# Eight-core attention and ternary feed-forward: the order of sums, readings and waits around tile pairs

**Profiler page.** One profiled execution on the slowest core, in us unless ns is written; L12 is line 12 of the kernel. 1 busy time (PEld: TensorE's weight loads), 2 busy tenths in 40 slices (PEclk: granted clock), 3 DMA queues, 4 the chain that ended last, 5 costly groups with the idle time before them and its releaser, 6 DMA issues.

```text
span 1643.6 us, 25834 instructions; the slowest of 8 cores (1638.7 to 1643.6 us)
## 1 busy us (share of the span) xinstructions
PE 1544.0 (94%) x8036; PEld 738.6 (45%) x8036; DVE 966.3 (59%) x2056; ACT 669.7 (41%) x1125; POOL 189.2 (12%) x301
## 2 busy tenths in 40 slices
PE   6878999999999999789999999999999999999995
PEld 3434454545445444334444444444444444444442
DVE  1323244453435544577776866877776787787752
ACT  1246554545424324334443344434444434444421
POOL 3111100010000001001111110111111111010101
PEclk9989999999999999999999999999999999999997
DMA  9946465766326559213222231331322223131101
GB/s 149 205 148 173 147 188 179 212 199 199 103 81 198 158 180 282 90 39 78 65 80 62 65 103 40 87 81 39 103 65 82 61 65 103 39 103 40 38 15 52
DMA packets 59462, 180.53 MB, mean 110 GB/s; under 512 B 6976, under 2 KB 15168, under 8 KB 59328
## 3 DMA queue, kind: packets, MB, share of 16 engines
q0 software_dynamic: 33552, 111.69, 26.3%
q1 hardware_dynamic: 21168, 50.41, 10.5%
q10 hardware_dynamic: 4608, 16.78, 2.5%
HBM read 147.39 MB, written 41.94 MB: 115 GB/s over the span
## 4 chain that ended last, share of the span: by engine, by line
PE 73%; DVE 10%; issue 7%; DMA 6%; ACT 2%; POOL 1%; DVEq 1%; ACTq 0%; POOLq 0%
PE bank L1421 19%; PE pav L1449 14%; PE pav L1360 13%; PE bank L1332 12%; PE pav L1461 5%; PE bank L1316 5%; DMA big<-enc 3%; DMA med<-w1t 3%; DVE stats L998 2%; PE bank L1390 2%; PE bank L1293 2%; DVE med L942 1%; PE bank L1413 1%; DVE stats L972 1%; DVE big L1120 1%
## 5 line engine op out<-in xcount | busy, mean ns | idle before, releaser
L1421 PE MATMUL bank<-big,med 128*128 128x512 fp8e4 x2048 | 476.8, 381 | 0.0
L807 ACT ACTIVATE big<-bank,stats 128x512 f32<-128x512 f32 x256 | 174.0, 691 | 365.1 <-PE bank L1421 350.1
L1421 PEld LDWEIGHTS bank<-big,med 128*128 128x128 bf16 x2048 | 194.6, 98 | 216.2 <-issue 18.9
L1332 PE MATMUL bank<-big,med 128*128 128x512 bf16 (+3 forms) x1152 | 251.5, 364 | 1.4 <-DVE med L880 1.4
L1360 PE MATMUL pav<-big,med 128*128 128x512 bf16 x1056 | 233.1, 379 | 0.8 <-ACT med L714 0.8
L998 DVE TENSOR_REDUCE stats<-big 128x1 f32<-128x512 f32 x256 | 170.1, 683 | 92.4 <-ACT big L807 75.4
L1449 PE MATMUL pav<-big 128*128 128x512 fp8e4 x832 | 189.0, 384 | 26.9 <-DVE big L1125 26.9
L727 ACT CAST med<-bank 128x1024 bf16<-128x1024 int8 x160 | 161.3, 1010 | 17.3 <-PE bank L1390 16.8
L1360 PEld LDWEIGHTS pav<-big,med 128*128 128x128 bf16 x1056 | 102.8, 98 | 121.3 <-issue 1.1
L1332 PEld LDWEIGHTS bank<-big,med 128*128 128x128 bf16 x1152 | 107.6, 98 | 104.1 <-issue 4.6
L900 DVE TENSOR_SCALAR_CACHE_REDUCE med<-bank 128x512 f32<-128x512 f32 x84 | 57.9, 691 | 154.2 <-PE bank L1332 149.6
(11 more groups left out here) (110 smaller groups left out, 1445.4 us busy)
## 6 DMA issues: line engine op xcount, KB each, us to landing
y1pre_h<-med ACTq DMA_DIRECT2D x32, 512.0 KB, 4.6
med<-w1t SPq DMA_DIRECT2D x32, 512.0 KB, 6.2
med<-w1t POOLq DMA_DIRECT2D x32, 512.0 KB, 4.7
med<-w2t POOLq DMA_DIRECT2D x32, 512.0 KB, 5.8
med<-w2t SPq DMA_DIRECT2D x32, 512.0 KB, 4.3
med<-y1pre_h POOLq DMA_DIRECT2D x32, 512.0 KB, 4.3
med<-enc POOLq DMA_DIRECT2D x32, 512.0 KB, 5.7
med<-b2b_i POOLq DMA_DIRECT2D x32, 512.0 KB, 7.4
```

Of the source, the lines that this page charges most:

```text
L807: q.activation(hbig(sup), bank[pf.slot[i, sup]][:, :], AF.Gelu, scale=s1c[:, i % 2:i % 2 + 1]).then_inc(s_g, 1)
L1332: mm = t.matmul(b[:, 0:w], encR(e)[:, 128 * (qi % 4):128 * (qi % 4 + 1)], efm(e, 512 * s, 512 * s + w), start=(e == 0), stop=(e == 7))
L1421: mm = t.matmul(bank[pf.slot[i, sup]][:, :], xf[:, 128 * d:128 * (d + 1)], w1tb(d)[:, 512 * sup:512 * (sup + 1)], start=False, stop=(d == 7))
```

**Old kernel.**

- time, median of 3 runs: 1645.87 us (1645.08 to 1646.43)
- time of the profiled execution: 1645.11 us
- its span, core 4 (cores: 1638.7 to 1643.6 us): 1643.6 us
- granted TensorE clock, mean: 0.98
- PE busy: 1544.0 us, 94%
- DVE busy: 966.3 us, 59%
- ACT busy: 669.7 us, 41%
- share of the DMA queues q0 and q1: 26.3%, 10.5%
- chain that ended last: PE 73%, DVE 10%, issue 7%, DMA 6%, ACT 2%, POOL 1%

**Reference program.**

```
def attn(encoding, R):                       # encoding (8, 4096, 1024)
    encR = einsum('bnd,de->bne', encoding, R)
    scores = einsum('bnd,bmd->bnm', encR, encoding) + causal mask
    return einsum('bnm,bmd->bnd', softmax(scores), encoding)

def bitlinear(x, W, b):                      # ternary W, 8-bit rows of x
    w_scale = clip(mean(abs(W)), EPS);  Wq = clip(round(W / w_scale), -1, 1) * w_scale
    x_scale = clip(max(abs(x), axis=-1), EPS)
    xq = clip(round(x * (127 / x_scale)), -128, 127) * (x_scale / 127)
    return einsum('bnd,hd->bnh', xq, Wq) + b

x = layernorm(x + attn(x, R))
x = layernorm(x + bitlinear(gelu(bitlinear(x, W1, b1)), W2, b2))   # 1024 -> 4096 -> 1024
```

**Modification.** It moves `h_sum(r, 3)` from behind the reductions of banks 4 and 5 to between the readings of P1 and P2. It moves the 16 weight sums on by two places: none before tile 0 is quantized, 4, 6 and 6 in the first three pairs in place of 6, 6 and 4. The gelus of banks 0, 2, 4 and 6, which write over what `quant_h` reads, each wait for the quarter that they overwrite; before, bank 0 waited for all four. At the end, tile 30's two readings come first in DVE's last pair, ahead of `epi_b` and `final` of earlier tiles; the square of tile 29 on ACT comes behind the copies of tile 31's four quarters; tile 30 is normalized before tile 31 is read; and its store is issued before the last reciprocal root on POOL.

```diff
--- before.py
+++ after.py
@@ -664,8 +664,11 @@
             for p in range(NP + 2):
                 a, b, r = 2 * p, 2 * p + 1, p - 1
                 if p >= 2:
+                    if p == NP + 1:
+                        out_store(2 * (p - 2))
                     rstd_second(2 * (p - 2) + 1)
-                    out_store(2 * (p - 2))
+                    if p <= NP:
+                        out_store(2 * (p - 2))
                     out_store(2 * (p - 2) + 1)
                 next_load(2 * p + 4)
                 if 2 * p + 2 < NT:
@@ -802,8 +805,8 @@
 
             def gelu(i, sup):
                 q.wait_ge(s_f, pf.index[i, sup] + 1)
-                if sup == 0 and i >= 1:
-                    q.wait_ge(s_hq, 4 * i)
+                if sup % 2 == 0 and i >= 1:
+                    q.wait_ge(s_hq, 4 * (i - 1) + sup // 2 + 1)
                 q.activation(hbig(sup), bank[pf.slot[i, sup]][:, :], AF.Gelu,
                              scale=s1c[:, i % 2:i % 2 + 1]).then_inc(s_g, 1)
 
@@ -845,7 +848,7 @@
                                 x_out(i + 1)
                             else:
                                 h_out(i - 1, key[2])
-                        if sup == 0 and i % 2 == 0 and p >= 2:
+                        if sup == (4 if i == NT else 0) and i % 2 == 0 and p >= 2:
                             square_second(2 * (p - 2) + 1)
                         if sup == 4 and i + 2 < NT:
                             square_first(i + 2)
@@ -1156,14 +1159,17 @@
                 win = by_sevens(r)
                 early = 0 <= r < NPL
                 plain = r == NP - 1
+                if plain:
+                    read_tile(2 * r, 0)
+                    read_tile(2 * r, 1)
                 if r >= 1:
 
                     epi_b(2 * r - 1)
                 if a < NT:
                     red(a, 0)
                     red(a, 1)
-                if p < 3:
-                    weight_sum(6 * p)
+                if p in (1, 2):
+                    weight_sum(6 * p - 2)
                 if p >= 1 and b < NT:
                     xprep_a(b)
                 if a < NT:
@@ -1175,19 +1181,19 @@
                 if win:
                     h_sum(r, 1)
                     h_sum(r, 2)
-                if p < 3:
-                    weight_sum(6 * p + 1)
+                if p in (1, 2):
+                    weight_sum(6 * p - 1)
+                if 2 <= p <= NP:
+                    final(2 * p - 4)
                 if p >= 2:
-                    final(2 * p - 4)
                     final(2 * p - 3)
                 if win:
                     read_part(r, "P1")
+                    h_sum(r, 3)
                     read_part(r, "P2")
                 if early:
                     read_tile(2 * r, 0)
                 if plain:
-                    read_tile(2 * r, 0)
-                    read_tile(2 * r, 1)
                     epi_a(2 * r, rd[2 * r, 1])
                 if a + 2 < NT:
                     ysum(a + 2)
@@ -1196,12 +1202,10 @@
                     red(a, 5)
                     if a + 2 < NT:
                         variance(a + 2)
-                if win:
-                    h_sum(r, 3)
                 if a < NT:
                     red(a, 6)
-                if p < 3:
-                    weight_sum(6 * p + 2)
+                if p in (1, 2):
+                    weight_sum(6 * p)
                 if a < NT:
                     red(a, 7)
                 if early:
@@ -1209,6 +1213,8 @@
                     epi_a(2 * r, rd[2 * r, 1])
                 if a < NT:
                     quant_h(a)
+                if p == 0:
+                    weight_sum(0)
                 if win:
                     h_sum(r, 4)
                 if win:
@@ -1218,7 +1224,7 @@
                     red(b, 0)
                     red(b, 1)
                 if p < 3:
-                    weight_sum(6 * p + 3)
+                    weight_sum(6 * p + 1)
                 if a + 2 < NT:
                     xprep_a(a + 2)
                 if b < NT:
@@ -1228,7 +1234,7 @@
                 if b < NT:
                     red(b, 3)
                 if p < 3:
-                    weight_sum(6 * p + 4)
+                    weight_sum(6 * p + 2)
                 if early:
                     read_tile(2 * r + 1, 0)
                 if win:
@@ -1247,7 +1253,7 @@
                         variance(b + 2)
                     red(b, 6)
                 if p < 3:
-                    weight_sum(6 * p + 5)
+                    weight_sum(6 * p + 3)
                 if b < NT:
                     red(b, 7)
                     quant_h(b)
@@ -1259,6 +1265,7 @@
                     epi_a(2 * r + 1, rd[r, "P4"])
                 if plain:
                     epi_b(2 * r)
+                    final(2 * r)
                     read_tile(2 * r + 1, 0)
                     read_tile(2 * r + 1, 1)
                     epi_a(2 * r + 1, rd[2 * r + 1, 1])
```

**Estimate beforehand.** TensorE was taken to bound the feed-forward, with only its waits to win: 1645.9 - 25 (pairs) - 5.5 (start) - 6 (end) = 1609.4, say 1609 us. The range was 1603 to 1620 us.

**Outcome.** The edit saved 2.2% of the run time.

The kernel after the change took 1609.63 us (median), the one before 1645.91 us; the ratio is 0.9778, with a 95% interval of 0.9759 to 0.9797. That is 36.3 us less, and faster beyond doubt. The forecast was 1609 us.

What follows compares the result with a forecast made beforehand.

Steps and rivals of the forecast that it cites:

- The third sum, 25 us: Pairs with seven products: third activation sum made between readings of P1 and P2 removes P7's 26.9 us wait; gain 25 us.
- 1 to 2 us back: Pairs: loss allowed for pushing back P2's reading, the next row sum, ScalarE's square and gelus 5 to 7 by 1.22 us.
- The forecast named the quantizing: Pairs: the tile's quantizing comes about 0.5 us later against TensorE 2.2 us earlier, about using up its slack.
- The start of the feed-forward, 5.5 us: Feed-forward start: without two weight sums ahead of the row sum, 5 us kept and perhaps 1 more of clock.
- The wait of 4.89 us: Feed-forward start: TensorE's first idle wait, behind two weight sums of 2.28 us; claimed to fall by some 4 us.
- the later one: Feed-forward start: TensorE's 1.73 us wait; later transposes still wait for preparation of tile 2, behind two sums.
- the 5 us of the forecast: Feed-forward start: gain kept after the first wait falls and later transposes wait for tile 2, before perhaps 1 us of clock.
- The end, 6 us: Feed-forward end: last tile starts 3.8 us earlier, some 2 us of clock returns, last stores about 0.6 us sooner; gain 6 us.
- The way to the other side: Pairs: pushed-back row sum and square cost TensorE 2.5 us in 12 pairs, ends gain nothing: 1650 us; chance of slower 0.01.

**Why the prediction was right.**

The forecast was a sum of three gains, 25 us in the pairs, 5.5 us at the start of the feed-forward and 6 us at its end; measured were 36.3 us less, 1645.91 to 1609.63 us. The main cause is the third activation sum on VectorE. TensorE's product P7, one of the seven half-sized products of a pair, had waited 26.9 us for it over 12 pairs: with that one operation moved between VectorE's readings of P1 and P2, and nothing else, the stretch from tile 2 to tile 30 became 25.4 us shorter on all eight cores, and the kernel took 1621.8 us against 1648.9 us on the same chip. The steady pair, the usual distance between the starts of two even tiles, went from 58.2 to 56.3 us. The mechanism of each part was right. That the sum came out within 1 us is in part luck, for in each part terms are missing or too small that cancel.

**The third sum, 25 us: right in kind and size, with two errors that nearly cancel.** The forecast took the wait of 26.9 us whole and gave 1 to 2 us back for work pushed later on ScalarE and VectorE. First, in the kernel before the granted clock fell behind two of P7's waits (on three of the cores, behind three), and the 16 matmuls behind it took 5.1 to 5.3 us in place of 3.61:

```profile
863.37 5.17 PE L1449 MATMUL pav<-big 128*128 128x512 fp8e4 x16 [2.49 <-DVE big L1125]
```

Those two pairs took 60.0 and 59.9 us and, with the third sum alone moved, 56.5 us, which returned 3.1 us more than the other pairs' 1.9 us each. This was left out of the forecast for the pairs. Second, what was given back is then 26.9 + 3.1 - 25.4 = 4.6 us and not 1 to 2. The forecast named the quantizing, come late against a TensorE 2.2 us sooner. What TensorE waited for was one step further on: the copy of the first quarter on ScalarE, which may not overwrite the activations before the fourth sum has read them, and that sum stood right behind the quantizing (in the new kernel ScalarE waited 25.1 us for it in 11 times, and in none of them before the change). With the fourth sum made earlier, where VectorE had been idle, the pairs gave 5.2 us more and the steady pair took 55.9 us. The thirteenth pair with seven products had no wait to give: there is no next tile to prepare, and the third sum came in time.

**The start of the feed-forward, 5.5 us: right for the start, in part by luck, and a debt was overlooked.** The forecast said that two weight sums of 2.28 us held the row sum, through it ScalarE's square and gelus, and through them TensorE. The wait of 4.89 us fell to 0.93 us and the later one grew from 1.7 to 2.8 us, as said; but these two give only 2.9 us, and the 5 us of the forecast do not follow from its own terms. At equal clock the stretch from tile 0 to tile 2 went from 63.5 to 57.6 us, 5.9 us. The rest came from a third wait that the forecast didn't name, of the transposes behind the copies, 4.42 us before and 2.7 to 2.9 us after, and from 32 matmuls that took 8.94 us behind the long wait and now take 7.08 us; some of that is lost again at a lower clock behind the later waits. The step that was missing is that the sums moved on don't vanish: pair 2 has six in place of four. With the weight sums alone moved the kernel's ratio was 0.9969 (0.9930 to 1.0007), for 2.9 us of the gain came back as waits of TensorE around tiles 5 to 8. In the whole change 1.7 us were left of this debt: the stretch of the pairs took 793.6 us, against 791.9 us with the third sum alone.

**The waits of the gelus by quarters, to which the forecast gave nothing: right to within 1.5 us.** With the old wait for all four quarters put back into the whole change, the ratio was the same, 0.9783 (0.9768 to 0.9797) against 0.9784 (0.9769 to 0.9799) on the same chip. In its traces the distance from tile 6 to tile 8, which the weight sums crowd, is 1.7 us longer on every core and the whole stretch 1.5 us. So the new waits do one thing: they keep the debt of the weight sums at 1.7 us, which is 3.2 us without them.

**The end, 6 us: right in each part, and each a little small.** The forecast was 3.8 us for the start of the last tile's products, 2 us for their clock and 0.6 us for the stores. The traces show 4.0 us (from 20.57 to 16.60 us between the starts of the last two tiles' products), 2.35 us (64 matmuls in 13.98 in place of 16.33 us) and 0.9 us (from the start of the last reading to the end of the span 14.35 and then 13.48 us). The end alone gave a ratio of 0.9958 (0.9945 to 0.9971), 6.9 us.

Together, by stretches at equal clock: 5.9 at the start, 23.7 in the pairs and 7.2 at the end are 36.8 us. The pairs gave 1.3 us less than forecast, and the start and the end 0.4 and 1.2 us more. The way to the other side that was named, by which work pushed back costs more than 2.2 us a pair, did exist, but at 0.3 to 0.4 us a pair.

**What to carry to other kernels.**

Where an engine that works in strict order makes an input late, look for an earlier place for that one operation in its list, and follow operation by operation what it pushes back: 1.22 us of work in each pair, moved by a few places, was worth 25.4 us here over 12 pairs. When the bounding engine gains 2 us a round, look at every release that had less slack than that, which means one that came less than 2 us ahead of its use, the permission to overwrite a buffer included; such a one showed no wait before and cost 5 us. Work put off out of a tight stretch is a debt, to be added up where it lands.

**What the runs showed of the hardware that was not expected.**

Waits of TensorE of 2.2 to 2.5 us sometimes lowered its clock behind them and mostly did not: of 12 such waits, one a pair, in the kernel before, two (on three cores three) were followed by matmuls at half rate. Behind the first of the twelve this happened on all 8 cores, behind the others on different cores in different pairs, 19 times of 96 in all. In every trace without these waits the granted clock stayed at full rate from tile 2 to tile 30 on every core. The same held for the first 32 matmuls of the feed-forward, 7.08, 8.77 or about 9.8 us behind an equal wait of 2.87 us, in the kernel before as in all others. At the end of the kernel before, weight loads stood 0.43 us apart behind the wait of 2.77 us and then 0.22 us. The Trainium skill (TensorE: Matmul & The Clock Gate, section "Part 1: The HAM clock gate") says that the gate that watches TensorE's activity lets through just two rates, 1.2 and 2.4 GHz, and that how many matmuls run at the lower one when a kernel starts varies from run to run. The trace agrees on the two rates, with 0.43 and 0.22 us between weight loads, and it shows the same scatter in mid-kernel, behind waits: 7.08, 8.77 or about 9.8 us for the same 32 matmuls. For a forecast it means that a wait taken away is worth its length plus a share of a lowered clock, here 3.1 us on 26.9 us.
